# Four encoder layers as one unrolled pipeline of two token halves, with states and sums in token layout

### What is the reference?

```python
B, S, D, H, L = 16, 64, 256, 16, 4         # 16 sequences of 64 tokens, DK = 16
def _linear_attention(q, k, v):
    qp = jax.nn.elu(q) + 1.0
    kp = jax.nn.elu(k) + 1.0
    kv = jnp.einsum('bshd,bshm->bhmd', kp, v)
    ksum = jnp.sum(kp, axis=1)
    z = 1.0 / (jnp.einsum('blhd,bhd->blh', qp, ksum) + EPS_ATTN)
    return jnp.einsum('blhd,bhmd,blh->blhm', qp, kv, z)

def _encoder_layer(x, Wq, bq, Wk, bk, Wv, bv, Wo, bo, W1, b1, W2, b2, ln1_s, ln1_b, ln2_s, ln2_b):
    h = _layernorm(x, ln1_s, ln1_b)
    q = (h @ Wq + bq).reshape(b, t, H, DK)      # k and v in the same way
    ...
    attn = _linear_attention(q, k, v).reshape(b, t, d)
    x = x + (attn @ Wo + bo)
    h = _layernorm(x, ln2_s, ln2_b)
    h = jax.nn.relu(h @ W1 + b1) @ W2 + b2      # width 1024 inside
    return x + h
```

### What was edited?

The loop becomes straight code in one block. After layer 0's attention of both halves, the work runs in six periods: in each, the feed-forward of one half (i, a) encloses the attention of the other half (j, b): three `up` products, the norm, a fourth `up`, keys and values, queries, then one `up` each between states, sums, transposes and out-projection, and the `down` products last. Weights are held in two sets and loaded ahead. Each tile keeps its values with eight ones columns behind each 128 (`v_aug`, 136 wide). A state is one product per sequence and feature half, from 64 rows; the sums have the tokens on the partitions: a 64-token query block against 136 state columns gives numerators and eight head denominators side by side. VectorE inverts 16 columns a tile, multiplies, and TensorE turns the result back (`turn`). The keys' Relu pass goes; elu(k)+1 is taken as max(k+1, min(exp(k), 1)). The statistics of each tile are taken right behind its addition. The last norm of each half is done inside the block, and the last bias is added to x early, on GpSimd.

```diff
+def layernorm(nc, env, stage, src, nat, dst_T, loads=(), begun=(), begun_in=None):
...
+    BANKS = 8
+    def __init__(self, order):
+        self.order, self.at = order, {}
+        self.by_act, self.by_dve = [], []
+        for g, item in enumerate(order):
+            self.at[item[0:4]] = g
+            self.by_act.append(sum(x[4] == "act" for x in order[:g + 1]))
+            self.by_dve.append(g + 1 - self.by_act[-1])
+    def bank(self, *item):
+        return self.at[item] % self.BANKS
+    def made(self, *item):
+        return self.at[item] + 1
+    def act_taken(self, *item):
+        return self.by_act[self.at[item]]
+    def dve_taken(self, *item):
+        return self.by_dve[self.at[item]]
...
...
+        order = (norm1(0, 0) + norm1(0, 1) + keys_values(0, 0) + queries(0, 0)
+                 + keys_values(0, 1) + states(0, 0) + queries(0, 1) + sums(0, 0) + states(0, 1)
+                 + turned(0, 0) + sums(0, 1) + outs(0, 0) + turned(0, 1) + outs(0, 1)
+                 + norm2(0, 0) + ups(0, 0, range(FT)) + downs(0, 0, range(3)) + norm2(0, 1)
+                 + downs(0, 0, [3]))
+        periods = [(i, a, j, b) for n in range(L - 1)
+                   for i, a, j, b in ((n, 1, n + 1, 0), (n + 1, 0, n + 1, 1))]
+        for i, a, j, b in periods:
+            order += (ups(i, a, range(3)) + norm1(j, b) + ups(i, a, [3]) + keys_values(j, b)
+                      + queries(j, b) + ups(i, a, [4]) + states(j, b) + ups(i, a, [5])
+                      + sums(j, b) + ups(i, a, [6]) + turned(j, b) + ups(i, a, [7])
+                      + outs(j, b) + downs(i, a, range(3)) + norm2(j, b) + downs(i, a, [3]))
+        order += ups(L - 1, 1, range(FT)) + downs(L - 1, 1, range(HALF))
+        ring = Ring(order)
+        norms = [(1, 0, 0), (1, 0, 1), (2, 0, 0), (2, 0, 1), (1, 1, 0)]
+        for i, a, j, b in periods:
+            norms += [(2, j, b), (1, i + 1, a) if i + 1 < L else (3, L, a)]
+        norms += [(3, L, 1)]
+        nth = {x: n + 1 for n, x in enumerate(norms)}
+        biased = {x: n + 1 for n, x in enumerate(x for x in norms if x[0] < 3)}
+        att_order = [(0, 0), (0, 1)] + [(j, b) for _, _, j, b in periods]
+        att_nth = {x: n + 1 for n, x in enumerate(att_order)}
...
+                        nc.gpsimd.memset(v_aug[:, :, :, P:W], 1.0).then_inc(padded, 1)
+                        pool.wait_ge(padded, 1)
+                        for norm, i, c in norms:
+                            if (norm, c) == (1, 0):
+                                wait_att(pool, i)
+                                nc.gpsimd.tensor_scalar(bk[i % 2][:, :], bk[i % 2][:, :], 1.0, None,
+                                                        ALU.add).then_inc(bk_ready, 1)
+                                pool.wait_ge(bk_ready, i + 1)
+                            if (norm, i, c) == (1, 0, 0):
                                 nc.gpsimd.tensor_tensor(
+                                    env.x[:, :, :], env.x[:, :, :],
+                                    lnf[:, 1, :].unsqueeze(1).broadcast_to([P, T, D]), ALU.add
+                                    ).then_inc(x_based, 1)
+                                pool.wait_ge(x_based, 1)
+                            if norm == 3:
+                                continue
+                            if norm == 2:
+                                wait_ffn(pool, i)
+                            pool.wait_ge(rows_ready, HALF * nth[norm, i, c])
+                            ts = slice(c * HALF, (c + 1) * HALF)
+                            bias = (bo if norm == 1 else b2)[i % 2]
+                            nc.gpsimd.tensor_tensor(
+                                y[:, ts, :], y[:, ts, :],
+                                bias[:, :].unsqueeze(1).broadcast_to([P, HALF, D]), ALU.add
+                                ).then_inc(y_biased, 1)
+                            pool.wait_ge(y_biased, biased[norm, i, c])
 
                     @block.tensor
                     def _(pe):
...
+                        for g, (kind, i, c, j, _) in enumerate(order):
+                            if g >= ring.BANKS:
+                                if order[g - ring.BANKS][4] == "act":
+                                    pe.wait_ge(act_out, ring.by_act[g - ring.BANKS])
                                 else:
+                                    pe.wait_ge(dve_out, ring.by_dve[g - ring.BANKS])
+                            put, r = ps[:, g % ring.BANKS, :], i % 2
+                            cols = slice(c * NH, (c + 1) * NH)
+                            tile = slice(c * NH + j * P, c * NH + (j + 1) * P)
                             if kind in ("norm1", "norm2"):
...
+                                        put, wq[r][:, k, j * P:(j + 1) * P], env.h_T[:, k, cols],
                                         start=(k == 0), stop=(k == KT - 1))
+                            elif kind == "state":
+                                if j % 2 == 0:
+                                    continue
+                                if g >= ring.BANKS + 1:
+                                    if order[g - 1 - ring.BANKS][4] == "act":
+                                        pe.wait_ge(act_out, ring.by_act[g - 1 - ring.BANKS])
+                                    else:
+                                        pe.wait_ge(dve_out, ring.by_dve[g - 1 - ring.BANKS])
+                                pe.wait_ge(padded, 1)
+                                pe.wait_ge(k_ready, 2 * att_nth[i, c] - 1 + j // HALF)
+                                t = c * HALF + j // 2
+                                for f in range(KT):
+                                    for b in range(2):
+                                        rows = slice(b * S, (b + 1) * S)
+                                        last = nc.tensor.matmul(
+                                            ps[:, (g - 1 + b) % ring.BANKS, f * W:(f + 1) * W],
+                                            k_nat[rows, t, f * P:(f + 1) * P], v_aug[rows, t, f, :],
+                                            start=True, stop=True)
+                                        if f == KT - 1 and b == 0:
+                                            last.then_inc(product, 1)
+                            elif kind == "sum":
+                                pe.wait_ge(q_ready, att_nth[i, c])
+                                pe.wait_ge(dve_out, ring.dve_taken("state", i, c, 2 * j + 1))
+                                for f in range(KT):
+                                    for b in range(2):
+                                        at = (2 * j + b) * S
+                                        last = nc.tensor.matmul(
+                                            put[b * S:(b + 1) * S, f * W:(f + 1) * W],
+                                            q_T[:, c, f, at:at + S],
+                                            kv[:, c * 2 * HALF + 2 * j + b, f, :],
+                                            start=True, stop=True)
+                            elif kind == "turn":
+                                pe.wait_ge(dve_out, ring.dve_taken("sum", i, c, HALF - 1))
+                                for t in range(HALF):
+                                    last = nc.tensor.transpose(
+                                        put[:, t * P:(t + 1) * P],
+                                        env.rows[:, c * HALF + t, j * P:(j + 1) * P], env.ident)
+                            elif kind == "out":
+                                pe.wait_ge(act_out, ring.act_taken("turn", i, c, KT - 1))
                                 for k in range(KT):
                                     last = nc.tensor.matmul(
+                                        put[:, 0:D], att_T[:, k, j * P:(j + 1) * P],
+                                        wo[r][:, k, :], start=(k == 0), stop=(k == KT - 1))
+                            elif kind == "up":
+                                pe.wait_ge(act_out, ring.act_taken("norm2", i, c, KT - 1))
+                                wait_ffn(pe, i)
+                                for k in range(KT):
+                                    last = nc.tensor.matmul(
+                                        put, w1[r][:, k, j * P:(j + 1) * P], env.h_T[:, k, cols],
+                                        start=(k == 0), stop=(k == KT - 1))
                             else:
+                                pe.wait_ge(act_out, ring.act_taken("up", i, c, FT - 1))
                                 for k in range(FT):
                                     last = nc.tensor.matmul(
+                                        put[:, 0:D], hid_T[:, k, j * P:(j + 1) * P],
+                                        w2[r][:, k, :], start=(k == 0), stop=(k == FT - 1))
                             last.then_inc(product, 1)
 
                     @block.scalar
                     def _(act):
...
+                        primes = Steps(act, primed)
+                        def ready_for(func):
+                            if primes.n:
```

(160 more changed lines are left out.)

493 lines of the change are left out of this document (163 added, 330 removed).

### What did one profiled run look like?

The page is one execution under the profiler, slowest core; times in us unless marked ns, Lnnn a source line. Parts: engine busy times, 40 slices in busy tenths (PEclk is TensorE's granted clock), DMA queues, the critical chain, the costliest instruction groups (busy, mean ns, idle before and its releaser), DMA issues. The chain is left out here.

```text
span 3895.6 us, 90605 instructions
## 1 busy us (share of the span) xinstructions
PE 3463.1 (89%) x39288; PEld 2431.6 (62%) x39288; DVE 2101.9 (54%) x4194; ACT 1694.1 (43%) x3084; POOL 681.2 (17%) x331
## 2 busy tenths in 40 slices
PE   6999999688999788999977997999999789998975
PEld 4676777566666467778853354777777555554553
DVE  4667667665444337677653646455656443333336
ACT  4767777422222138777633643344444231111222
POOL 1776776310010000000021110111110000000001
PEclk9999999899999899999987998999999889999986
DMA  2111111011100322455001000111110002320610
GB/s 74 40 36 36 53 36 36 17 38 38 38 27 11 121 101 77 161 189 170 3 15 48 0 1 28 57 56 38 56 52 24 23 27 89 104 75 9 227 56 15
DMA packets 156774, 224.36 MB, mean 58 GB/s; under 512 B 39887, under 2 KB 136075, under 8 KB 156268
## 3 DMA queue, kind: packets, MB, share of 16 engines
q1 hardware_dynamic: 156396, 218.80, 17.0%
HBM read 217.72 MB, written 1.05 MB: 56 GB/s over the span
## 5 line engine op out<-in xcount | busy, mean ns | idle before, releaser
L3067 POOL TENSOR_TENSOR x_sc<-x_sc,h_T 128x2048 f32<-128x2048 f32 (+1 forms) x105 | 441.7, 4240 | 224.9 <-ACT h_T L3278 224.9
L2883 ACT ACTIVATE x_sc<-x_sc,x_nb 128x2048 f32<-128x2048 f32 (+1 forms) x112 | 210.6, 1880 | 297.5 <-DVE x_sc L2932 297.4
L2932 DVE SCALAR_TENSOR_TENSOR x_sc<-ps,x_nb,x_cap 128x2048 f32<-128x2048 f32 (+1 forms) x112 | 246.2, 2198 | 49.1 <-PE ps L2824 49.1
L3352 DVE TENSOR_TENSOR x_most<-x_most,ps 128x512 f32<-128x512 f32 (+1 forms) x352 | 234.6, 685 | 61.5 <-PE ps L3184 35.7
L1630 ACT ACTIVATE s1i_both<-ps,s_less,s_rs_s 128x64 f32<-128x64 f32 x624 | 213.6, 426 | 41.6 <-DVE s_less L1741 41.6
L3257 ACT COPY x_sc<-ps 128x1024 f32<-128x1024 f32 x192 | 179.1, 942 | 89.7 <-PE ps L3184 51.6
L3271 ACT ACTIVATE x_sc<-x_sc 128x2048 f32<-128x2048 f32 (+1 forms) x112 | 200.6, 1792 | 25.5 <-POOL x_sc L3067 21.4
L3140 PE MATMUL ps<-x_wv,x_ctx_T 128*128 128x256 f32 (+1 forms) x832 | 203.1, 386 | 0.0
L2795 PE MATMUL ps<-x_ctx_T,x_wk 128*128 128x401 f32 (+1 forms) x512 | 200.0, 517 | 1.5 <-PEq L44 1.5
L2803 PE MATMUL ps<-x_wv,x_ctx_T 128*128 128x256 f32 (+1 forms) x832 | 197.7, 379 | 0.0
L3132 PE MATMUL ps<-x_ctx_T,x_wk 128*128 128x401 f32 (+1 forms) x512 | 194.6, 518 | 3.4 <-POOL x_v L3096 3.4
(11 more groups left out here) (532 smaller groups left out, 7047.9 us busy)
## 6 DMA issues: line engine op xcount, KB each, us to landing
x_ctx_T<-in_ctx_T SPq DMA_DIRECT2D x32, 1601.0 KB
s1i_ctx_T<-in_ctx_T SPq DMA_DIRECT2D x16, 1601.0 KB, 7.3
x3i_ctx_T<-in_ctx_T SPq DMA_DIRECT2D x16, 1601.0 KB, 6.9
s1i_ctx_n<-in_ctx SPq DMA_DIRECT2D x16, 1536.0 KB
x3i_ctx_n<-in_ctx SPq DMA_DIRECT2D x16, 768.0 KB
h<-in_ctx SPq DMA_DIRECT2D x12, 896.0 KB
e_w<-in_L_attn_W SPq DMA_DIRECT2D x8, 1024.0 KB
rows<-in_ctx SPq DMA_DIRECT2D x12, 640.0 KB
```

The costliest lines, as they stand in the source:

```text
L2883: nc.scalar.activation(x, x, ACT.Square, scale=DH ** -0.5, bias=nb[0:keys, 0:1]).then_inc(squared, 1)
L2932: nc.vector.scalar_tensor_tensor(out=slot[0:keys].rearrange("p r m h j q -> p (r m h) (j q)")[:, :, 0:width], in0=score_banks[0:keys].rear ...
L3067: return eng.tensor_tensor(x, x, most_of, ALU.subtract)
L3352: ins = nc.vector.tensor_tensor(best[0:keys, rs], best[0:keys, rs], score_banks[0:keys, rs, :, j, :], ALU.max)
```

### How long did it take before?

| | |
|---|---|
| time, median of 3 runs | 3892.61 us (3891.49 to 3898.49) |
| profiled execution | 3897.41 us, span 3895.6 us |
| PE busy in the span | 3463.1 us (89%) |
| DVE, ACT, POOL busy | 2101.9, 1694.1, 681.2 us |
| mean granted TensorE clock | 0.944 |
| the encoder (L0_attn), first instruction to last | 759.9 us to 1287.8 us |

### Faster or slower?

The kernel now needs 2.5% less time.

| | before | after |
|---|---|---|
| time, median | 3892.05 us (3884.41 to 3898.49, 4 runs) | 3792.47 us (3788.03 to 3802.40, 4 runs) |
| ratio | | 0.9749 (95% interval 0.9729 to 0.9768) |
| profiled execution, its span | 3897.41, 3895.6 us | 3802.40, 3800.6 us |
| encoder, first instruction to last | 759.9 to 1287.8: 527.9 us | 765.6 to 1194.5: 428.9 us |
| everything else (span less encoder) | 3367.7 us | 3371.7 us |

The kernel is 99.6 us faster (medians), and the encoder alone is 99.0 us shorter in the traces. The other sublayers vary from run to run: in the traces of this study they took 3357 to 3372 us.

What follows compares the result with a forecast made beforehand. TensorE bounds the encoder, but not fully: 49.3 us idle and some 22 us slow clock. Gains of 46, 4 and 10.5 less 4 for the start make about 57 us less, 3836 us, range 3808 to 3864.

Steps and rivals of the forecast that it cites:

- gaps and the slow clock behind them: TensorE in the four layers: 49.3 us idle and some 22 us slow clock; of 71 us 25 stay, 46 go.
- the end shrinks: Last product taken to last addition: 16.5 us become 6 with one half's norm, product and addition left, minus 10.5.
- the start grows a little: Encoder's start: the first keys wait for both halves' norms, plus 4 us.
- the products themselves stay about equal: Attention: states and sums 8 us each a layer, transposes 2, against about 19 now; minus 4 us over four layers.
- up to 28 us more go: Attention's 64-row products: if pairs overlap in the array, up to 28 us less, outside the sum.
- the first attention, which nothing covers: Layer 0's attention: with one or two us a period, it makes up the 25 us of idle and slow clock left.
- the ups inside attention: Attention's gaps: independent up products, about 1.7 us each, fill them, so nearly all handovers are covered.
- the missing ends of the loop: Ends of the layer loop: the change takes them away; no size of their own given.
- The 3.25 us before the second queries: Attention: gap of 3.25 us before half 1's queries, which then take 5.37 us for eight records; to be filled with ups.
- the work a period leaves the other engines: Each period: about 25 us for VectorE and 17 for ScalarE under 51 us of products, covering nearly all handovers.
- the feared rise: Small handovers 6 us more a period, 64-row records at three times the pace: 36 and 128 us back, near 4000; slower 0.03.

### Why the direction was right and the size wrong

The forecast was 57 us less, 3836 us, with a range down to 3808; measured were 99.6 us less, 3792.5 us. It said that TensorE bounds the encoder, that gaps and the slow clock behind them can be filled, that the end shrinks and the start grows a little, and that the products themselves stay about equal. Term by term, from the traces of the two kernels (stretches of the layers: 492.3 us before, 398.5 us after):

| term | forecast | measured |
|---|---|---|
| idle and slow clock of TensorE in the layers | -46 (71 to 25) | -62 (47.6 idle and, as a twentieth of 444.7 at a clock of 0.95, 22.2 slow clock, to 8.1 idle at clock 1.00) |
| the products at full clock | -4 | -32 (444.7 x 0.95 = 422.5 to 390.3) |
| from the last product taken to the last addition | -10.5 | -10.5 (16.5 to 6.0) |
| from the first instruction to the first product of a layer | +4 | +5.3 (19.1 to 24.4) |
| sum | -57 | -99 |

**The main miss: the products do not stay equal.** The forecast priced the new 64-row states and 64-column sums at the pace of full 128 x 128 records, 8 us each a layer, and named their possible overlap ("up to 28 us more go") outside the sum. They do overlap. 32 such records take 2.07 us where that pace gives 4.0; with both products of each pair put in the same half of the array (that kernel leaves out the second sequence's keys and values and overwrites half of the sums; count, shapes and order stay), they take 3.97 and 3.92 us, TensorE is busy 27.3 us longer, and the kernel takes 3815.1 us, 22.6 more. So of the 28 us missed in this term 27 are the overlap. The forecast's own pace, 16 us a layer for states and sums, would give 32 us for a full overlap; its 28 has no working. And 3836 less 28 is 3808, just the range's lower end: the range had room for the overlap alone and for nothing else that might go better, and the overlap had no chance of its own. The price did stand in the trace of the kernel before, though not in this sublayer. A later one makes 64-column products whose neighbours are written to partitions 0 to 63 and 64 to 127 in turn; beside them the old states of the encoder, full records of nearly the same width:

```profile
931.35 3.65 PE L793 MATMUL ps<-e_v_own,e_k_nat 128*128 128x258 f32 x16
...
1575.80 5.44 PE L1563 MATMUL ps<-s1i_ctx_n,s1i_both 128*64 128x257 f32 x48
```

At the pace of the first row, 48 records would take 11 us; the second has them in half of that. For pairs of 64 rows and 128 columns the trace has only much narrower ones (at most 34 columns), which give no such comparison. The Trainium skill states it (TensorEngine Tiling (Array Packing), section "Key Properties": different tiles can execute in parallel; section "Theoretical Speedup": up to 2 times for a dimension of at most 64). The 2.07 against 3.92 us agree, here for float32.

**The second miss: 25 us of idle and slow clock were left, 8 are there.** The forecast left 25 us for the first attention, which nothing covers, and one or two us a period; the six periods have 2.8 us of waits together, 0.47 each, at a clock of 1.00, and the rest of the layers 5.3. The cover is not thick, though. With all eight up products placed ahead of the other half's attention the waits return, 1.3, 2.6 and 0.8 us among them, the out-projection behind them takes 5.4 us instead of 3.6, and the kernel takes 3849.8 us, 57 more (50.7 by the trace). That is the worst order tried: one half's attention with nothing beside it.

**What was credited to the wrong cause.** The forecast gave the recovery of idle time and slow clock to the ups inside attention and to the missing ends of the loop. In straight code with the new products, but with attention and feed-forward in the old sequence, the kernel takes 3817.0 us: 75 us faster than before, 25 slower than the change. So the title's pipeline, attention inside the feed-forward, is worth a fifth to a quarter of the gain (24.6 us, 18.3 by the trace). TensorE in the layers, from its first product itself to the last one taken, shows what each step took:

| kernel | layers, us | TensorE stands | busy | granted clock |
|---|---|---|---|---|
| before | 491.9 | 47.2 | 444.7 | 0.95 |
| the new products alone, in the old loop | 471.3 | 54.4 | 416.9 | 0.95 |
| with them keys before queries, half 1's norm earlier, no Relu pass | 452.2 | 42.7 | 409.4 | 0.96 |
| straight code in one block, old sequence | 421.1 | 25.9 | 395.2 | 0.99 |
| the change | 398.4 | 8.1 | 390.3 | 1.00 |

Of the 62 us of idle and slow clock that the change recovers, about 40 are there without any interleaving of layers, the whole slow clock but some 4 us among them; interleaving takes the idle time from 25.9 to 8.1 us. The rest of the gain is the overlapping products and the end (with the old end alone put back 3801.4 us, 8.9 more). The 3.25 us before the second queries, which the forecast named as a gap to fill with ups, shrank to 1.91 us, now before the second half's keys, when the keys came before the queries, the Relu pass went and the second half's norm was turned right after the first queries: in the old loop with the new products that brought 3878.6 to 3856.0 us. Which of the three did it was not tested apart.

**Shorter products pay in part.** The new products alone in the old loop made TensorE 27.8 us less busy in the layers, and the encoder 20.7 us shorter: TensorE got through sooner and then waited for keys (1.6 us) and for a norm (3.6 us, where 1.0 stood before), 7.2 us more idle time in all. In the pipeline 27.3 us of busy time are worth 22.6 us. By the traces the two are close; the median of the old loop with the new products is only 12.4 us lower, and its six runs spread over 13 us, so how much of it reaches the time is not settled. The other way round, the Relu pass put back into the pipeline costs nothing (3793.9 us), because there the chain is covered.

**What was right.** The direction; the end to 0.1 us; the start's longer wait to 1.3 us; the work a period leaves the other engines (about 25 us for VectorE and 17 for ScalarE under 51 us of products were forecast, 21.9 and 16.8 under 49.4 measured); and that the feared rise, 64-row records at three times the pace and 6 us of new waits a period, did not come.

What stays open: writing the loop's four turns out, blocks kept, gave 7 us (3883.9 us), mostly as shorter busy time of TensorE: its second queries, behind the same wait of 3.25 us, took 3.67, 5.16, 6.59 and 3.67 us in the four layers, where the kernel before took 5.37 in each. The run does not show why the clock followed differently. With one trace of each kernel, the part of every gain that is clock can hold such luck. And in the run with the new products alone part of the new wait came from an order that I chose, so what a better order in the old loop would give wasn't measured.

### What carries over to other kernels?

When a product uses 64 rows or 64 columns, put its neighbour in the other half of the array: the pair then costs about one (2.1 against 3.9 us for 32 float32 records), and price it so before forecasting; look for such a pair in the whole trace, not only in the stage that changes. Where TensorE bounds, look at the clock behind each gap too, which may have fallen or not, and fill the gap with a product that waits for nothing; but try first how far one block of straight code with keys before queries gets, which here brought back about 40 of the 62 us of idle and slow clock without any overlap of layers. Work at a stage's serial start and end counts in full (10.1 us for the end), work in a covered chain counts nothing.

### What did the runs show of the hardware?

- Pairs in different halves overlap for rows (states, 64x136) and for columns (sums), and strict alternation isn't needed: in the order A A B B the sums take 2.12 us, alternating 2.07, in one half 3.92.
- Slow products can follow gaps. After 1.3, 2.6 and 0.8 us of waits sixteen out-projection records take 5.38 us at a granted clock of 0.68, without waits 3.62 at 1.00. In the steady periods the clock stays at 1.00 through waits of 0.2 to 0.3 us. The same wait does not always bring the same clock: behind 3.25 us of it, eight records of 512 columns took 3.67 us at 1.00, 5.16 at 0.71 and 6.59 at 0.55 in three layers of one run.
- GpSimd and VectorE hinder each other. Four normalising instructions take 3.03 us beside a GpSimd addition over x of 4.76 us, and 1.38 us once that addition is moved; the first of the four took 2.06 us and ended 0.16 us behind the addition. The other way round, a GpSimd addition over half of y takes 3.40 us beside VectorE's passes and 2.35 us with VectorE idle. The Trainium skill has this as an exclusive lock on a shared pair of ports (SBUF — State Buffer, section "Who interferes with whom"); the 2.06 us fit with waiting for the GpSimd instruction to end.
